# The turns of the attention stage in a graph and expert kernel: transpose mode or plain products with the identity

**Profile.** One profiled execution on the slowest core, in us unless ns is written; L12 is line 12 of the kernel. 1 busy time (PEld: TensorE's weight loads), 2 busy tenths in 40 slices (PEclk: granted clock), 3 DMA queues, 4 the chain that ended last, 5 costly groups with the idle time before them and its releaser, 6 DMA issues. The chain is left out here.

```text
span 2151.0 us, 38592 instructions
## 1 busy us (share of the span) xinstructions
PE 2018.6 (94%) x11571; PEld 1617.3 (75%) x11571; DVE 1539.3 (72%) x3628; ACT 1283.1 (60%) x3507; POOL 1283.3 (60%) x1224
## 2 busy tenths in 40 slices
PE   7799999999999999999999766899999999999997
PEld 5566666666666666666666466899999999999996
DVE  6389999999999999999999797644444444444442
ACT  4688888888887887877878654533323333332332
POOL 2277777777777777777777300255555555555553
PEclk9899999999999999999999955999999999999999
DMA  9665555565565565565655696522222222222221
GB/s 261 201 195 170 172 178 170 176 177 169 171 181 170 173 177 170 168 178 168 173 171 168 222 295 210 38 40 36 38 38 36 40 35 40 36 38 38 36 40 23
DMA packets 164107, 280.47 MB, mean 130 GB/s; under 512 B 36736, under 2 KB 115361, under 8 KB 163778
## 3 DMA queue, kind: packets, MB, share of 16 engines
q0 software_dynamic: 66720, 149.75, 29.6%
q1 hardware_dynamic: 88618, 121.01, 18.1%
q10 hardware_dynamic: 8568, 7.25, 1.0%
HBM read 240.94 MB, written 36.97 MB: 129 GB/s over the span
## 5 line engine op out<-in xcount | busy, mean ns | idle before, releaser
L660 POOL DMA_INDIRECT arena<-h_tab,src x880 | 853.1, 969 | 315.9 <-issue 245.6
L1613 ACT ACTIVATE arena<-psum,arena 128x128 f32<-128x128 f32 x840 | 240.1, 368 | 519.4 <-PE psum L1563 519.4
L826 PE MATMUL psum<-arena 128*128 128x256 f32 x1760 | 478.9, 395 | 1.2 <-issue 1.2
L847 PE MATMUL psum<-arena 128*128 128x264 f32 x1760 | 475.3, 394 | 0.7 <-DVE arena L938 0.7
L1563 PEld LDWEIGHTS psum<-arena 128*128 128x128 f32 x3360 | 394.2, 193 | 7.5 <-issue 2.2
L1563 PE MATMUL psum<-arena 128*128 128x128 f32 x3360 | 394.7, 276 | 1.8 <-DVE arena L1635 1.8
L847 PEld LDWEIGHTS psum<-arena 128*128 128x128 f32 x1760 | 321.4, 190 | 96.4 <-issue 45.8
L826 PEld LDWEIGHTS psum<-arena 128*128 128x128 f32 x1760 | 318.0, 191 | 82.3 <-issue 37.8
L1579 PE MATMUL psum<-arena 128*128 x1680 | 379.8, 379 | 0.0
L1525 POOL DMA_INDIRECT out_rows<-arena,src x105 | 212.9, 2027 | 247.5 <-DVE arena L1648 244.6
L1579 PEld LDWEIGHTS psum<-arena 128*128 128x128 f32 x1680 | 311.1, 190 | 38.0
(11 more groups left out here) (222 smaller groups left out, 1849.1 us busy)
## 6 DMA issues: line engine op xcount, KB each, us to landing
arena<-rel_list SPq DMA_DIRECT2D x110, 512.0 KB
arena<-in_W SPq DMA_DIRECT2D x16, 1024.0 KB, 12.3
arena<-h_tab,src POOLq DMA_INDIRECT x880
arena<-ea_slots SPq DMA_DIRECT2D x440, 27.0 KB
arena<-in_x SPq DMA_DIRECT2D x12, 896.0 KB, 8.5
h_tab<-arena SPq DMA_DIRECT2D x6, 924.0 KB, 9.4
out_rows<-arena SPq DMA_DIRECT2D x5, 896.0 KB, 5.1
xn<-arena ACTq DMA_DIRECT2D x5, 896.0 KB, 6.6
```

The lines of the kernel that those rows point to most:

```text
L660: pool.indirect_dma_start(rows[:, s % RING, k, :], None, d.h_tab[:, :], bass.IndirectOffsetOnAxis(ap=c.src[:, s * U + k:s * U + k + 1], ax ...
L826: last = nc.tensor.matmul(ps[:, HDT + x, y * UE:(y + 1) * UE], hj[:, (s // 2 * 2 + y) % HJ, x * P:(x + 1) * P], oht[:, half % OT, (u + y) ...
L847: last = nc.tensor.matmul(ps[:, AGG + a % 2, 0:HS], oh[:, a % OH, k, :], rows[:, a % RING, k, :], start=(k == 0), stop=(k == U - 1))
L1613: last = nc.scalar.activation(hT[:, b, h * P:(h + 1) * P], ps[:, UP + 2 * b + half, h % 4 * P:(h % 4 + 1) * P], ACT.Gelu, bias=b1_now[:, b ...
```

**Starting point.**

| | us |
|---|---|
| median of 3 runs (lowest, highest) | 2157.13 (2156.3, 2157.46) |
| profiled execution, its time | 2152.78 |
| profiled execution, its span | 2151.0 |
| TensorE busy | 2018.6 (94%) |
| VectorE busy | 1539.3 (72%) |
| ScalarE busy | 1283.1 (60%) |
| mean granted clock of TensorE | 0.965 |

**Computes.**

```python
x = x + gnn(layernorm(x), ...)          # 6250 nodes x 256, 100000 edges, 8 heads: softmax over the edges of a node
x = x + ffn(layernorm(x))               # 8 experts, top 2, hidden size 1024

def ffn(x):                             # the part that the stage around the change feeds
    logits = xt @ Wr + br               # 256 -> 8
    probs = softmax(logits)
    top_p, top_idx = top_k(probs, 2)
    xn = (xt - mu) * rsqrt(var + 1e-5)
    xe = xn * ln_g[e] + ln_b[e]
    h = gelu(xe @ W1[e] + b1[e])
    y = h @ W2[e] + b2[e]
    out = sum over the two experts of weight * y
```

**Modification.** The two turns of a node tile in `attend` are written as matrix products: the normalised tile is the stationary operand, the identity matrix the moving one, without the transpose mode. Operands, PSUM destinations, order and semaphores stay the same.

```diff
                 if n >= 3:
                     pe.wait_ge(xT_copied, n - 2)
                 for m in range(KH):
-                    last = nc.tensor.transpose(ps[:, bank(n), m * P:(m + 1) * P], xn[:, i % 2, k, m * P:(m + 1) * P], c.ident[:, :])
+                    last = nc.tensor.matmul(ps[:, bank(n), m * P:(m + 1) * P], xn[:, i % 2, k, m * P:(m + 1) * P], c.ident[:, :], start=True, stop=True)
                 last.then_inc(xT_made, 1)
```

**After the run.** Change in run time: +0.93%.

| | before | changed |
|---|---|---|
| median, us | 2156.65 (8 runs) | 2176.07 (7 runs) |
| span of the profiled execution, us | 2151.0 | 2172.5 |
| TensorE busy, us | 2018.6 | 2045.2 |
| matmul instructions | 11571 | 11669 |
| mean granted clock | 0.965 | 0.96 |

The ratio is 1.0093, 95% interval 1.0082 to 1.0105: the change makes the kernel about 19.4 us slower. There are 98 more matmul instructions, one for each turn.

The account below looks back on a forecast made before the run. The prediction took TensorE at half clock to bound the end of `attend`; with the clock raised by plain turns, VectorE's waits shrink and 2157.1 - 7.6 = 2149.5 us, range 2147 to 2158 us.

Parts of the forecast that it names:

- the bound: End of `attend`: TensorE at 1.2 GHz is the bound, 1.18 us a tile; VectorE waits 12.1 us in three waits behind it.
- plain turns would raise the clock: `attend`: plain turns, taken to act like the route stage's plain products, raise the clock from half in the first long group, about 1265 us.
- What full clock is worth: End of `attend`: a tile costs about 0.81 us, VectorE's waits shrink from 12.1 to some 4 us, all behind comes 8 us earlier.
- The rival: `attend`: clock stays at half (gaps or 8-column instructions); 42 tiles cost 19 us more, less some 4 us idle: 2172 us; slower 0.13.

**Why the prediction was wrong.**

**The main cause.** `attend` stayed at 1.2 GHz, since the router's 8-column products between the turns held TensorE's clock down, and at that clock the change only added work: a plain 32-bit product is two matmul instructions where the transpose is one. From the first group of seven tiles on, 42 tiles went from 1.18 us of TensorE to 1.70 us each. Before, TensorE lay just under VectorE's pace in the first of these groups (busy 8.81 of 10 us against 9.89) and was the bound at the end; with the change it is the bound all through them. That is 42 x 0.52 = 22 us, less 1.7 us by which TensorE's waits for normalised tiles between them became shorter (3.5 us before, 1.8 us after). The stage, from VectorE's first instruction to the start of its last step, grew from 83.7 us to 104.5 us, and the kernel from 2156.65 us to 2176.07 us. With transposes kept but each done twice the stage took 100.0 us: the doubled count alone gives most of it.

**Right: the bound.** The forecast had TensorE at half clock as the bound at the end of the stage, with VectorE's waits of 1.80, 3.31 and 6.99 us behind its queue. All three grew, to 6.39, 5.97 and 9.66 us, when TensorE's work did.

**The step that failed: plain turns would raise the clock.** The forecast compared a stretch of transposes and 8-column products, which stayed at 0.50 for 14 us while busy for 13.39 of them, with a stretch of plain 109-column products that rose, and put the difference down to the transpose mode. Those two stretches differ in the width of the products as well, and that mattered. The changed kernel kept the clock at 0.50 from 1260 to 1330 us, in which TensorE was busy for 9.39 us or more of every 10 us. With the router's products widened from 8 to 128 columns, at the same 1.71 us a tile, it rose 6 us into the first group of seven tiles, and with transposes beside the widened products it rose too. With the router's products left out it rose as well, and it did so whether the turns were plain products or transposes done twice. With random numbers in place of the identity, beside 8-column products, it did not rise. So the 8-column products between the turns kept the clock down; the form of the turns did not decide it.

**Transposes raise the clock too.** With transposes as TensorE's only work in the stage (32-bit, each done twice) the granted clock was 0.75 from 1270 to 1280 us and 1.00 from 1300 to 1310 us, up from 0.50. The page "TensorE: Matmul & The Clock Gate" of the Trainium skill, section "Part 4: PE-mode transpose", says that the full clock does not engage for the transpose mode, which "doesn't count as PE-busy the same way". The runs here differ, and the measurement decides.

**What full clock is worth: near in size, not tested as forecast.** The forecast priced an instruction of a turn at 0.11 us at full clock, which holds where the clock rose (four plain ones took 0.45 us). It expected a tile at 0.81 us and the stage some 8 us shorter (7.6 us in its sum). No run had plain turns beside 8-column products at full clock, so the 0.81 us stays untested. Where the clock came up with transposes and the router's products widened to 128 columns, the stage was 7.7 us shorter than before, with 4.4 us of VectorE's last waits left of 12.1 us, and the kernel took 2148.66 us against 2156.83 us. With plain turns and widened router's products, where a tile has eight long instructions, it was only 3.8 us shorter. The kernel with plain turns and no router's products says little here, though its stage was 8.0 us shorter: five tiles took it 4.64 us even at half clock, 0.93 us each, under VectorE's 1.32 us a tile (9.23 us for seven).

**The rival was named, with too small a price and chance.** The forecast's other side was the outcome: the clock stays at half, among other reasons since half of the instructions have 8 columns, 42 x 0.45 less 4 us of idle time, 2172 us, chance 0.13. Two terms were off. A tile gained 0.52 us and not 0.45: the added price had been doubled from full clock (four times 0.11 us), while at half clock the turns of a tile went from 0.46 us to 0.99 us. And only 1.7 us of idle time was filled, not 4.

**What to carry to other kernels.**

A busy TensorE is not one at full clock: read the granted clock of the stretch itself. When two stretches that differ in the clock are compared, count everything in which they differ before one thing is taken for the cause; here these were the mode of the turns and the width of the products between them. The cheap test is to change one width. Before a 32-bit transpose is written as a plain product, count it as two instructions, and price them at the clock that the stage has, not at the one that it might get.

**What was not expected of the hardware.**

TensorE stayed at 1.2 GHz from 1236 us to the end of the changed kernel's stage, busy for 9.39 us or more of every 10 us between 1260 and 1330 us; 8-column products alternated with 128-column ones all the while. Giving the small products 128 columns brought the clock to 2.4 GHz. At half clock it left a tile's cost at 1.71 us with plain turns and raised it from 1.18 us to 1.28 us with transposes. Sixteen times the columns made the kernel 0.4% faster with transposes, and took it from 2176 us to 2154 us with plain turns. Only the widths 8 and 128 were tried, so where between them the clock begins to rise stays open. Beside the 8-column products an instruction of a turn also took longer at half clock (0.25 us) than beside others of 128 columns (0.21 us); why was not tried.
